# The end of a relation layer as one block in groups of four tiles, and half of its one-hots on ScalarE

## Chip, cores, metric

One core of a Trainium2 chip. The metric is the device time of one execution in microseconds (us).

## What is computed

A graph of 3125 nodes with 256 features and 50,000 edges sorted by destination goes through four layers, each with a residual: a graph attention network, experts with top-two gates, relation attention, and experts with softmax gates. The change is in the last two:

```python
# relation attention, on x = layernorm(x); 4 heads of 64
Q, K, V = (enh @ Wq + bq), (enh @ Wk + bk), (enh @ Wv + bv)      # enh = x + 0.1 * query_emb
scores = einsum('ehd,ehd->eh', Q[dst], K[src] + 0.2 * rel_w[relation]) / 8
w = softmax of scores over the edges of one dst
agg = segment_sum(w * V[src], dst)
msgs = where(deg > 0, agg, V)
out = layernorm(msgs @ Wo + bo + x) * gamma + beta
# experts, on x = layernorm(x + out); 8 experts
gate = softmax(x @ Wr + br)
y = sum over e of gate[e] * (relu(bn2(relu(bn1(x @ W1[e])) @ W2[e])) @ Wo[e] + bo[e])
```

## The kernel before

Nodes lie in 25 tiles of 128 (`NT`; D = 256, `KD` = 2 halves of it). `xs` holds x in SBUF throughout. Each engine's program is in order; semaphores join them; a block ends when all engines have ended, and `clear_semaphores` between the larger parts is a barrier of all engines. DMAs issued by one engine (here SP) start in the order in which they are issued.

`relation_attention` runs these blocks one after another. `project_relation` normalises x into `normed` (kept in SBUF), turns it on TensorE, and makes queries (SBUF) and a DRAM table of keys and values, in groups of four tiles. `gather_scores` gathers a table row for each edge, makes the scores and spills the value half to DRAM. `edge_softmax` turns scores to weights. `load_weights` (L1763) reads the values of all nodes back from the table into `msgs`. `aggregate` makes the sums: 416 chunks of 128 edges, four to a quad, 104 quads. Its reload (L1402), the rows and the one-hots go through a ring of four buffers. For a quad, SP reloads four chunks of rows; GpSimd multiplies three of them by their weights (L1412) and ScalarE the fourth, head by head (L1427), after it has copied the weights behind the rows (L1422); VectorE makes the four one-hots with one comparison (L1489); TensorE multiplies one-hot by rows, chunk by chunk, into one of eight PSUM banks (L1478); VectorE adds each result to its tile's sums (L1502), in one of two copies of the sums, which are added up at the end (L1512).

Then a block on VectorE alone divides the sums by the softmax denominators and puts V where a node has no edge (L3052 to L3062). `turn_and_project` turns `msgs` (L1691 on TensorE, L1736 on ScalarE), multiplies by Wo (L1703), and VectorE adds bias (L1663) and `normed` (L1666). The last block takes the row statistics of all tiles (L1553, L1556), the inverse root (ScalarE's Sqrt L1547 and VectorE's L1538 to L1542), normalises (L3087), and multiplies by gamma, adds beta and adds to `xs` (L3077, L3079), two thirds of the tiles on VectorE and one third on GpSimd.

After a clearing of semaphores, `feed_forward_all` takes `turn_and_project` again: statistics, normalising (L1642), turning, and scores for eight experts (L1703, with eight columns), while SP loads all expert weights and ten batch norm vectors (L1620, 4-byte pieces). A short block makes the gates and the batch norm's scale and bias; then `experts` runs, bound by TensorE, up to the end.

Of the kernel before, what the change touches and what calls it, by code (L numbers as in the profile page):

```python
# [13 lines left out]
P = 128  # L14
# [1349 lines left out]
def aggregate(nc, c, g, name, heads, width, spill, store, agg, kept=None, loads=()):  # L1364
# [12 lines left out]
    SUMS = agg.shape[1]  # L1377
    agg_flat = agg[:, :, :, :].rearrange("p s t w -> p (s t w)")
    with ExitStack() as s:
# [11 lines left out]
        extended = sem("extended")  # L1391
# [6 lines left out]
        with nc.Block() as block:  # L1398
# [24 lines left out]

# [59 lines left out]
            def _(v):  # L1483
                for n in range(SUMS):
                    nc.vector.memset(agg[:, n, :, :], 0.0).then_inc(zeroed, 1)
# [10 lines left out]
                def body(q, b):  # L1496
                    tiles = registers.of(q, b)
                    for k in range(K):
                        v.wait_ge(summed, q * K + k + 1)
                        wait_after(v, added, q * K + k + 1 - SUMS)  # L1500
                        place = agg_flat[:, bass.ds(tiles[k] * AW + k % SUMS * (NT * AW), AW)]
                        nc.vector.tensor_tensor(place, place, ps[:, (K * b + k) % BANKS, 0:AW], ALU.add).then_inc(added, 1)  # L1502
# [7 lines left out]
                for n in range(1, SUMS):  # L1510
                    v.wait_ge(added, quads * K + n - 1)
                    nc.vector.tensor_tensor(agg[:, 0, :, :], agg[:, 0, :, :], agg[:, n, :, :], ALU.add).then_inc(added, 1)  # L1512
# [1344 lines left out]
def project_relation(nc, c, t, g, w, x, normed, relation, relation_parts, resets, shift, query_parts, table):  # L2857
# [8 lines left out]
    groups = [(t0, min(B, NT - t0)) for t0 in range(0, NT, B)]  # L2866
    xT = sb("xT", [P, KD, NP])
# [10 lines left out]
    rounded, reduced = sem("rounded"), sem("reduced")  # L2878
# [6 lines left out]
    with nc.Block() as block:  # L2885
        @block.sync
        def _(sp):
# [6 lines left out]
            for i, (t0, n) in enumerate(groups):  # L2894
                sp.wait_ge(taken, 2 * (t0 + n))
                sp.dma_start(table.rearrange("(t p) n -> p t n", p=P)[:, t0:t0 + n, :],
                             kv[:, i % 2, 0:n, :]).then_inc(sent[i % 2], 16)
            for b in range(2):
# [110 lines left out]
def relation_attention(nc, c, g, w, xs, scratch):  # L3009
# [3 lines left out]
    with ExitStack() as s:  # L3013
# [3 lines left out]
        def sem(n):  # L3017
            return s.enter_context(nc.semaphore(f"r_{n}"))

        normed = sb("normed", [P, NT, D])  # L3020
# [9 lines left out]
        with ExitStack() as q:  # L3030
            query_parts = q.enter_context(nc.sbuf_tensor("r_query_parts", [P, NT, PARTS, D], BF16))
            with ExitStack() as t:
                project_relation(nc, c, t, g, w, xs, normed, relation, relation_parts, resets, shift, query_parts, table)
            gather_scores(nc, c, g, "r_a", table, spill, query_parts, D, H, D, store, relation=relation_parts)
        edge_softmax(nc, c, g, "r_b", H, store, False, 1.0 / C ** 0.5)
        msgs = sb("msgs", [P, NT, D])
        wo = sb("wo", [P, KD, D])
        rows3 = sb("rows3", [P, 3, D])
        load_weights(nc, "r_o", [(msgs[:, :, :], table.rearrange("(t p) n -> p t n", p=P)[:, :, D:2 * D])])
        with ExitStack() as a:  # L3040
            partial = a.enter_context(nc.sbuf_tensor("r_agg", [P, 2, NT, D + H + 1], F32))
            agg = partial[:, 0, :, :]
            aggregate(nc, c, g, "r_c", H, D, spill, store, partial)
            lone = a.enter_context(nc.sbuf_tensor("r_lone", [P, NT, 1], F32))
            recip = a.enter_context(nc.sbuf_tensor("r_recip", [P, NT, H], F32))
            fin = sem("fin")
            with nc.Block() as block:
                @block.vector
                def _(v):

                    step = Steps(nc, v, fin)
                    step.link(nc.vector.tensor_scalar(lone[:, :, :], agg[:, :, D + H:D + H + 1], -1.0, 1.0,  # L3052
                                                      ALU.mult, ALU.add))
                    step.link(nc.vector.tensor_tensor(recip[:, :, :], agg[:, :, D:D + H],
                                                      lone[:, :, :].broadcast_to([P, NT, H]), ALU.add))
                    step.link(nc.vector.reciprocal(recip[:, :, :], recip[:, :, :]))
                    step.mark(nc.vector.tensor_tensor(msgs[:, :, :], msgs[:, :, :],
                                                      lone[:, :, :].broadcast_to([P, NT, D]), ALU.mult))
                    part = agg[:, :, 0:D].rearrange("p t (h c) -> p t h c", h=H)
                    step.link(nc.vector.tensor_tensor(part, part, recip[:, :, :].unsqueeze(3).broadcast_to([P, NT, H, C]),  # L3060
                                                      ALU.mult))
                    step.link(nc.vector.tensor_tensor(msgs[:, :, :], msgs[:, :, :], agg[:, :, 0:D], ALU.add))  # L3062
        mT = sb("mT", [P, KD, NP])
        final = sb("final", [P, NT, D])
        turn_and_project(nc, c, "r_m", msgs, mT, False, loads=[
            (wo[:, :, :], by_halves(w["L1_gnn_Wo"])), (rows3[:, 0, :], spread_row(w["L1_gnn_bo"])),
            (rows3[:, 1, :], spread_row(w["L1_gnn_gamma"])), (rows3[:, 2, :], spread_row(w["L1_gnn_beta"]))],
            projections=[(wo, rows3[:, 0, :], normed, final, None)])
        stats, moments, rstd = sb("stats", [P, NT, 6]), sb("moments", [P, NT, 2]), sb("rstd", [P, NT])
        last_norm, asked, rooted = sem("last_norm"), sem("asked"), sem("rooted")  # L3070
        normalized, pool_rows = sem("normalized"), sem("pool_rows")
        SPLIT = 2 * NT // 3

        def scale_and_add(ns, step, t0, t1):

            for row, op in ((1, ALU.mult), (2, ALU.add)):
                step.link(ns.tensor_tensor(final[:, t0:t1, :], final[:, t0:t1, :],  # L3077
                                           rows3[:, row, :].unsqueeze(1).broadcast_to([P, t1 - t0, D]), op))
            step.link(ns.tensor_tensor(xs[:, t0:t1, :], xs[:, t0:t1, :], final[:, t0:t1, :], ALU.add))  # L3079

        with nc.Block() as block:
            @block.vector
            def _(v):
                step = Steps(nc, v, last_norm)
                row_statistics(nc, v, step, final, stats, moments, rstd, asked, rooted)
                for t in range(NT):
                    step.mark(nc.vector.tensor_scalar(final[:, t, :], final[:, t, :], moments[:, t, 0:1],  # L3087
                                                      rstd[:, t:t + 1], ALU.subtract, ALU.mult))
                v.wait_ge(last_norm, step.n)
                v.sem_inc(normalized, 1)  # L3090
                scale_and_add(nc.vector, step, 0, SPLIT)
                v.wait_ge(pool_rows, 3)

            @block.gpsimd
# [413 lines left out]
```

## Time and profile before

| | us |
|---|---|
| median of three runs (3743.4 to 3754.8) | 3753.74 |
| the profiled execution's own time | 3750.18 |
| its span, first to last instruction | 3748.3 |
| TensorE busy in the span (67%) | 2506.3 |
| VectorE busy (61%) | 2290.9 |
| ScalarE busy (30%) | 1137.8 |
| GpSimd busy (49%) | 1851.3 |

The profile is of one execution. Its times run from the span's start. The engines are PE (TensorE; PEld its weight loads), DVE (VectorE), ACT (ScalarE), POOL (GpSimd) and SP. An fp32 matmul shows as two passes, so eight records are four matmuls; a transpose shows as one. Consecutive instructions of one engine overlap a little, so the length of one is more than the distance to the next. What stands in brackets is the idle time before the instruction and what ended it. A row of the windows view gives the stretch, its length, busy us and records of PE, PEld, DVE, ACT and POOL, then the clock granted to TensorE (1.00 is full speed), the share of the DMA engines and GB/s.

### The profile page before, as it was taken

Reading aid. Unit: us, or ns where it says so; the run is one execution under the profiler, and the core shown is the slowest. Engines: PE = TensorE matmul, PEld = TensorE weight load, DVE = VectorE, ACT = ScalarE, POOL = GpSimd, SP = SyncE. Lnnn points to the kernel's source line nnn. Section 1 sums busy time; section 2 is a strip of 40 time slices with the busy share of each in tenths; the row PEclk is TensorE's granted clock in tenths of the full one; section 3 lists DMA queues with packets and bytes.
Section 4 is the critical chain, followed back from the end, with each engine's and each line's share of the span. In section 5 each row is a group of like instructions: output and inputs, shape, how many; then the busy total and the mean of one; then the engine's idle time right before and its main releaser. Section 6 shows DMA issues by size and latency. Waiting matters only on the chain. (4 is left out here: it accounts for less than half of the span.)

```text
span 3748.3 us, 48394 instructions
## 1 busy us (share of the span) xinstructions
PE 2506.3 (67%) x11025; PEld 1592.6 (42%) x11026; DVE 2290.9 (61%) x6196; ACT 1137.8 (30%) x2873; POOL 1851.3 (49%) x1909
## 2 busy tenths in 40 slices
PE   0455665533565551699975878888728852999998
PEld 0333443322443330466653533333316542656556
DVE  5467777757776547244436668788779988233333
ACT  0233343213554551355541210000014420222323
POOL 1277777337777753477710167777619942000000
PEclk9777787766887876799987965555559986899999
DMA  2655566314445541322231179999927732100000
GB/s 79 131 150 156 156 155 158 62 47 130 133 126 123 133 101 40 83 33 33 58 36 45 52 260 353 354 354 351 318 85 220 221 110 76 5 1 0 0 0 34
DMA packets 375079, 464.95 MB, mean 124 GB/s; under 512 B 98832, under 2 KB 314918, under 8 KB 374782
## 3 DMA queue, kind: packets, MB, share of 16 engines
q0 software_dynamic: 82944, 223.79, 22.8%
q1 hardware_dynamic: 265528, 215.57, 19.1%
q10 hardware_dynamic: 26438, 23.66, 2.0%
q8 instruction: 66, 1.08, 0.1%
q14 instruction: 103, 0.84, 0.1%
HBM read 370.35 MB, written 92.51 MB: 123 GB/s over the span
## 5 line engine op out<-in xcount | busy, mean ns | idle before, releaser
L2508 POOL DMA_INDIRECT c_a_rows<-table,g_src_col x832 | 809.5, 973 | 353.4 <-issue 236.8
L2635 PE MATMUL c_a_psA<-c_a_rows,c_a_onehot 128*128 128x273 f32 (+1 forms) x1664 | 522.5, 451 | 98.8 <-ACT c_a_rows L2567 75.9
L1099 POOL DMA_INDIRECT r_a_rows<-table,r_a_slot x416 | 394.1, 947 | 128.4 <-issue 101.1
L2397 DVE TENSOR_TENSOR c_agg<-c_agg,c_a_psA 128x273 f32 (+1 forms) x832 | 355.4, 427 | 118.9 <-PE c_a_psA L2635 84.9
L2635 PEld LDWEIGHTS c_a_psA<-c_a_rows,c_a_onehot 128*128 128x128 f32 x1664 | 322.7, 214 | 222.0 <-ACT c_a_rows L2567 124.9
L1129 PE MATMUL r_a_psE<-r_query_parts,r_a_onehotT 128*128 x1248 | 341.9, 412 | 102.8 <-DVE r_store L1064 91.3
L2557 ACT ACTIVATE c_a_onehot<-iota,g_lane_col 128x128 f32<-128x128 f32 x832 | 265.7, 390 | 304.1 <-PE c_a_psA L2635 278.9
L2508 POOL DMA_INDIRECT t_a_rows<-table,g_src_col x288 | 272.9, 948 | 142.8 <-issue 85.1
L3328 DVE SCALAR_TENSOR_TENSOR xs<-l_e_psY,l_gate,xs 128x256 f32 (+1 forms) x200 | 83.5, 477 | 345.2 <-PE l_e_psY L3268 344.9
L1412 POOL TENSOR_TENSOR r_c_rows<-r_c_rows,r_store 128x256 f32<-128x256 f32 x312 | 231.9, 774 | 107.0 <-DMA r_c_rows<-spill 105.6
L3289 ACT ACTIVATE l_e_hidden<-l_e_psH,l_bias,l_scale 128x512 f32<-128x512 f32 (+1 forms) x224 | 162.8, 732 | 358.7 <-PE l_e_psH L3256 358.3
L1478 PE MATMUL r_c_psA<-r_c_rows,r_c_onehot 128*128 128x261 f32 x832 | 211.5, 397 | 64.5 <-DVE r_c_onehot L1489 28.2
L1478 PEld LDWEIGHTS r_c_psA<-r_c_rows,r_c_onehot 128*128 128x128 f32 x832 | 150.8, 191 | 125.2 <-DVE r_agg L1502 76.5
L1129 PEld LDWEIGHTS r_a_psE<-r_query_parts,r_a_onehotT 128*128 128x128 bf16 x1248 | 121.1, 120 | 171.5 <-issue 118.1
L3256 PE MATMUL l_e_psH<-l_xT,l_w 128*128 (+2 forms) x448 | 182.1, 552 | 7.6 <-PEq L3402 7.4
L3256 PE MATMUL l_e_psH<-l_e_hidden,l_w 128*128 128x512 f32 (+1 forms) x448 | 181.1, 547 | 0.0
L3268 PE MATMUL l_e_psY<-l_wo,l_e_hidden 128*128 128x256 f32 x800 | 180.7, 379 | 0.0
L2387 DVE TENSOR_TENSOR c_a_rows<-c_a_rows 128x256 f32<-128x256 f32 x416 | 170.0, 419 | 2.6 <-ACT c_a_rows L2590 1.2
L1502 DVE TENSOR_TENSOR r_agg<-r_agg,r_c_psA 128x261 f32 x416 | 158.8, 421 | 15.9 <-PE r_c_psA L1478 13.4
L3268 PEld LDWEIGHTS l_e_psY<-l_wo,l_e_hidden 128*128 128x128 f32 x800 | 151.4, 190 | 38.3 <-issue 10.3
L1354 ACT ACTIVATE r_b_val<-r_b_ps 104x512 f32<-104x512 f32 x4 | 2.4, 597 | 541.2 <-PE r_b_ps L1314 541.2
L916 PE MATMUL t_a_beside_psY<-f_w,t_a_beside_hidden 128*128 128x256 f32 x640 | 152.7, 389 | 9.1 <-ACT t_a_beside_hidden L925 9.1
(607 smaller groups left out, 4368.9 us busy)
## 6 DMA issues: line engine op xcount, KB each, us to landing
spill<-r_a_rows SPq DMA_DIRECT2D x104, 512.0 KB, 6.4
r_c_rows<-spill SPq DMA_DIRECT2D x104, 512.0 KB, 4.7
c_a_lanes<-g_lane_rows SPq DMA_DIRECT2D x104, 128.0 KB, 3.8
c_a_rows<-table,g_src_col POOLq DMA_INDIRECT x832
g_marks<-c_a_onehotT SPq DMA_DIRECT2D x104, 128.0 KB, 3.7
c_a_onehotT<-g_marks SPq DMA_DIRECT2D x104, 128.0 KB, 2.5
r_a_onehotT<-g_marks ACTq DMA_DIRECT2D x104, 128.0 KB
t_a_lanes<-g_lane_rows SPq DMA_DIRECT2D x72, 128.0 KB
```

What stands on the lines that cost most here:

```text
L1099: nc.gpsimd.indirect_dma_start(out=rows[:, b, k, :], out_offset=None, in_=table[:, :], in_offset=bass.IndirectOffsetOnAxis(ap=slot[:, b, k ...
L1129: last = nc.tensor.matmul(psE[:, h, n, i * NV:(i + 1) * NV], onehotT[:, b, k, :], nodes_flat[:, bass.ds(tiles[k] * (PARTS * NV) + part * N ...
L1412: last = nc.gpsimd.tensor_tensor(per_head, per_head, store_flat[:, bass.ds((q * K + k) * W, heads)].unsqueeze(2) .broadcast_to([P, heads, ...
L1478: nc.tensor.matmul(ps[:, (K * b + k) % BANKS, 0:AW], onehot[:, b, k, :], weighted, start=True, stop=True).then_inc(summed, 1)
L2387: nc.vector.tensor_tensor(per_head, per_head, mine[:, width:width + H].unsqueeze(2) .broadcast_to([P, H, width // H]), ALU.mult).then_inc( ...
L2397: nc.vector.tensor_tensor(place, place, psA[:, n % BANKS, 0:RW], ALU.add).then_inc(added, 1)
L2508: nc.gpsimd.indirect_dma_start(out=rows[:, q % RQ, k, 0:width + H], out_offset=None, in_=table[:, :], in_offset=bass.IndirectOffsetOnAxis( ...
L2557: nc.scalar.activation(onehot[:, q % RING, k, :], c.iota[:, :], ACT.Abs, bias=g.lane[:, chunk:chunk + 1], scale=-1.0).then_inc(measured, 1)
L2635: nc.tensor.matmul(psA[:, n % BANKS, 0:RW], onehot[:, q % RING, k, :], rows[:, q % RQ, k, :], start=True, stop=True).then_inc(summed, 1)
L3256: last = nc.tensor.matmul(psA[:, banks[layer] + m, 0:tiles * P], weights[:, e, k, m * P:(m + 1) * P], src, start=(k == 0), stop=(k == inpu ...
L3268: last = nc.tensor.matmul(psB[:, e % 2, t // 2, (t % 2) * D:(t % 2 + 1) * D], bufs[-1][:, e % 2, k, t * P:(t + 1) * P], last_w[:, e, k, :] ...
L3289: nc.scalar.activation(bufs[layer][:, e % 2, m, 0:tiles * P], psA[:, banks[layer] + m, 0:tiles * P], func, bias=bias[:, e, m:m + 1], scale ...
```

## The change

The load block goes; `normed` is no longer kept in SBUF but stored to DRAM group by group in `project_relation`; the sums are two tensors of their own, `sums` outliving the layer; in `aggregate`, VectorE makes the first two one-hots of a quad (`BY_VECTOR = 2`) and ScalarE the other two, as Relu(1 - |lane - column|). A new `relation_end`, between two clearings of semaphores, does everything from the division to the gates in one block, in seven groups of four tiles (the last of one), each engine with its own written order. `relation_and_experts` calls it and then `experts`.

```diff
@@ aggregate, ScalarE
                     wait_after(act, summed, K * (q + 1 - RING))
                     nc.scalar.activation(rows[:, b, :, width:AW], store[:, bass.ds(q * K, K), :], ACT.Copy)
+                    for k in range(BY_VECTOR, K):
+                        nc.scalar.activation(onehot[:, b, k, :], c.iota[:, :], ACT.Abs,
+                                             bias=g.lane[:, bass.ds(q * K + k, 1)], scale=-1.0).then_inc(measured, 1)
+                    act.wait_ge(measured, (K - BY_VECTOR) * (q + 1))
+                    nc.scalar.activation(onehot[:, b, BY_VECTOR:K, :], onehot[:, b, BY_VECTOR:K, :], ACT.Relu, bias=1.0,
+                                         scale=-1.0)
                     act.wait_ge(loaded[b], round_of(q, b) + 16)
@@ aggregate, VectorE
-                        onehot[:, b, :, :], c.iota[:, :].unsqueeze(1).broadcast_to([P, K, P]),
-                        g.lane[:, bass.ds(q * K, K)].unsqueeze(2).broadcast_to([P, K, P]),
+                        onehot[:, b, 0:BY_VECTOR, :], c.iota[:, :].unsqueeze(1).broadcast_to([P, BY_VECTOR, P]),
+                        g.lane[:, bass.ds(q * K, BY_VECTOR)].unsqueeze(2).broadcast_to([P, BY_VECTOR, P]),
@@ project_relation, SP
             for i, (t0, n) in enumerate(groups):
+                sp.wait_ge(ready, t0 + n)
+                sp.dma_start(normed_d[:, t0:t0 + n, :], normed[:, t0:t0 + n, :]).then_inc(kept, 16)
                 sp.wait_ge(taken, 2 * (t0 + n))
@@ relation_attention
-        load_weights(nc, "r_o", [(msgs[:, :, :], table.rearrange("(t p) n -> p t n", p=P)[:, :, D:2 * D])])
...
+        aggregate(nc, c, g, "r_c", H, D, spill, store, (sums, more_sums))
@@ relation_end (new), SP
+            fetch_msgs(0)
+            for dst, source in small_loads:
...
+            fetch_final(0)
+            fetch_msgs(1)
+            for i in range(1, RN):
+                fetch_final(i)
+            for dst, source in bn_loads:
...
+            for i in range(RM, G):
+                fetch_msgs(i)
+                if i + 1 >= RN and i + 1 < G:
+                    fetch_final(i + 1)
+                for dst, source in weight_loads[(i - RM) * each:(i - RM + 1) * each]:
...
@@ VectorE: join = scalar_tensor_tensor(sums, msgs, lone) per tile; take = two adds of psP and final (normed), then
@@ measure; add_rows = xs + final, then measure; measure = bn_stats and bn_aggr per tile, inverse root, offset
+            for i in range(G + 2):
+                if i < G:
+                    join(i)
+                if 0 <= i - 1 < G:
+                    take(i - 1)
+                if 0 <= i - 2:
+                    add_rows(i - 2)
@@ GpSimd: divide = sums * recip; gain = final * gamma; shift = xs + beta, a group each
+            for i in range(G):
+                if i + 2 < G:
+                    divide(i + 2)
+                gain(i)
+                if i + 1 < G:
+                    shift(i + 1)
@@ TensorE: project and score have the bias as a matmul with a row of ones
+            for i in range(G + 2):
+                if i < G:
+                    turn(i)
...
+                    project(i)
+                if i >= 2:
+                    turn_last(i - 2)
+                    score(i - 2)
@@ ScalarE: copy = two halves of a group; normalize = Sqrt, then four Identity of a tile; normalize_last = the
@@ same for the second norm, then two copies of the turned halves
+            for i in range(G + 2):
+                if i < G:
+                    copy(i)
+                if 0 <= i - 1 < G:
+                    normalize(i - 1)
+                if i >= 2:
+                    normalize_last(i - 2)
```

## Rows read from the trace of the kernel before

**Rows 1.** Timeline around the loading block: start us, length us, engine, line.

```profile
2773.05 0.38 SPq L1763 DMA_DIRECT2D r_msgs<-table  x1
2785.39 2.65 SPq L1402 DMA_DIRECT2D r_c_rows<-spill  x4
...
2789.76 1.76 POOL L1412 TENSOR_TENSOR r_c_rows<-r_c_rows,r_store 128x256 f32<-128x256 f32 x3 [83.25 <-DMA r_c_rows<-spill]
```

**Rows 2.** Timeline, two rounds of one buffer in the loop of the sums.

```profile
2905.28 1.06 ACT L1427 ACTIVATE r_c_rows<-r_c_rows,r_store 128x64 f32<-128x64 f32 x4 [1.19 <-DMA r_c_rows<-spill]
2905.29 2.03 PE L1478 MATMUL r_c_psA<-r_c_rows,r_c_onehot 128*128 128x261 f32 x8 [0.43 <-POOL r_c_rows L1412]
2905.34 2.20 POOL L1412 TENSOR_TENSOR r_c_rows<-r_c_rows,r_store 128x256 f32<-128x256 f32 x3 [0.18 <-DMA r_c_rows<-spill]
...
2906.26 0.20 ACT L1422 ACTIVATE r_c_rows<-r_store 128x20 f32 x1
2906.48 1.43 DVE L1502 TENSOR_TENSOR r_agg<-r_agg,r_c_psA 128x261 f32 x4
...
2914.71 2.03 PE L1478 MATMUL r_c_psA<-r_c_rows,r_c_onehot 128*128 128x261 f32 x8 [0.25 <-DVE r_agg L1502]
```

**Rows 3.** DMA issues in 2830 to 3040: KB each, median us to landing.

```profile
r_c_rows<-spill SPq DMA_DIRECT2D x88, 512.0 KB, 4.8
```

**Rows 4.** VectorE's groups by line, 2700 to 3050: busy us, mean ns.

```profile
L1489 DVE TENSOR_TENSOR r_c_onehot<-iota,g_lane_col 128x512 f32<-128x512 f32 x104 | 86.4, 832 | 0.0
```

**Rows 5.** Timeline of ScalarE in the sums of an earlier layer.

```profile
899.68 1.28 ACT L2557 ACTIVATE c_a_onehot<-iota,g_lane_col 128x128 f32<-128x128 f32 x4 [3.79 <-PE c_a_psA L2635]
901.00 0.63 ACT L2560 ACTIVATE c_a_onehot<-c_a_onehot 128x512 f32<-128x512 f32 x1
901.53 0.89 ACT L2567 ACTIVATE c_a_rows<-c_a_rows 128x256 f32<-128x256 f32 x2
```

**Rows 6.** Timeline from the end of the sums to the experts.

```profile
3055.52 0.18 DVE L3052 TENSOR_SCALAR r_lone<-r_agg 128x25 f32<-128x25 f32 x1 [0.33 <-PEq L1398]
...
3083.37 5.12 PE L1703 MATMUL r_m_psP<-r_wo,r_mT 128*128 128x256 f32 x16 [1.93 <-DMA r_rows<-in_L_gnn_beta]
...
3088.32 1.04 PE L1691 MATMUL r_m_psX<-ident,r_msgs 128*128 128x128 f32 x8
...
3089.20 3.62 PE L1703 MATMUL r_m_psP<-r_wo,r_mT 128*128 128x256 f32 x16
...
3111.59 8.26 DVE L1553 BATCH_NORM_STATS2 r_stats<-r_final 128x6 f32<-128x256 f32 x25 [0.32 <-PEq L1610]
...
3122.20 0.32 DVE L1538 RECIPROCAL r_rstd<-r_rstd 128x25 f32<-128x25 f32 x1 [0.35 <-ACT r_rstd L1547]
...
3150.25 9.14 DVE L3079 TENSOR_TENSOR xs<-xs,r_final 128x4096 f32<-128x4096 f32 x1
3163.34 0.38 SPq L1616 DMA_DIRECT2D l_wr<-in_L_ffn_Wr  x1
...
3182.05 0.67 SPq L1620 DMA_DIRECT2D l_bn<-in_L_ffn_b  x1
...
3183.41 1.95 PE L1691 MATMUL l_n_psX<-ident,l_n_normed 128*128 128x128 f32 x8
...
3184.54 0.60 ACT L1736 ACTIVATE l_xT<-l_n_psX 128x512 f32<-128x512 f32 x1 [3.56 <-PE l_n_psX L1691]
...
3185.15 3.42 PE L1703 MATMUL l_n_psP<-l_wr,l_xT 128*128 128x8 f32 x16
...
3197.49 1.18 SPq L1620 DMA_DIRECT2D l_bn<-in_L_ffn_v  x1
...
3215.63 8.95 PE L3256 MATMUL l_e_psH<-l_xT,l_w 128*128 128x512 f32 x16 [7.44 <-PEq L3402]
```

**Rows 7.** Windows: busy us of each engine, granted clock (PEclk), DMA share.

```profile
3088.10:3099.00 10.90, 10.90 (x64) 9.76 (x63) 8.00 (x20) 3.25 (x6) 0.00 (x0) 1.00 0.00 0
3190.00:3200.00 10.00, 10.00 (x50) 10.00 (x49) 3.01 (x14) 2.36 (x5) 0.00 (x0) 0.50 0.90 6
```

More of the change, by code:

```diff
@@ L1376, in aggregate @@
     store_flat = store[:, :, :].rearrange("p c w -> p (c w)") if kept is None else None
-    SUMS = agg.shape[1]
-    agg_flat = agg[:, :, :, :].rearrange("p s t w -> p (s t w)")
+    SUMS = len(agg)
+    agg_flat = [part[:, :, :].rearrange("p t w -> p (t w)") for part in agg]
     with ExitStack() as s:
@@ L2854, in _, with project_relation @@
                     load_rows(sp, x_again, again, back)
-def project_relation(nc, c, t, g, w, x, normed, relation, relation_parts, resets, shift, query_parts, table):
+def project_relation(nc, c, t, g, w, x, normed_d, relation, relation_parts, resets, shift, query_parts, table):
     def sb(n, shape, dt=F32):
@@ L2866, in project_relation @@
     groups = [(t0, min(B, NT - t0)) for t0 in range(0, NT, B)]
+    normed = sb("normed", [P, NT, D])
     xT = sb("xT", [P, KD, NP])
@@ L2897, in _ @@
                              kv[:, i % 2, 0:n, :]).then_inc(sent[i % 2], 16)
+            sp.wait_ge(kept, 16 * len(groups))
             for b in range(2):
@@ L3032, in relation_attention @@
             with ExitStack() as t:
-                project_relation(nc, c, t, g, w, xs, normed, relation, relation_parts, resets, shift, query_parts, table)
+                project_relation(nc, c, t, g, w, xs, normed_d, relation, relation_parts, resets, shift, query_parts, table)
             gather_scores(nc, c, g, "r_a", table, spill, query_parts, D, H, D, store, relation=relation_parts)
         edge_softmax(nc, c, g, "r_b", H, store, False, 1.0 / C ** 0.5)
-        msgs = sb("msgs", [P, NT, D])
@@ L3037, in relation_attention @@
-        wo = sb("wo", [P, KD, D])
-        rows3 = sb("rows3", [P, 3, D])
-        load_weights(nc, "r_o", [(msgs[:, :, :], table.rearrange("(t p) n -> p t n", p=P)[:, :, D:2 * D])])
[L3040 to L3069, printed above, removed]
@@ L3081, in relation_attention @@
[L3081 to L3094, printed above, removed]
-            def _(pool):
-                pool.wait_ge(normalized, 1)
-                scale_and_add(nc.gpsimd, Steps(nc, pool, pool_rows), SPLIT, NT)
-            @block.scalar
-            def _(act):
-                take_root(nc, act, moments[:, :, 1], rstd[:, :], asked, rooted)
+        more_sums = sb("more_sums", [P, NT, D + H + 1])
@@ L3366, in feed_forward_top_two, with relation_and_experts @@
         experts(nc, c, "f_e", xT, xs, gate, [(w1, ACT.Gelu, None, b1)], w2, b2, ready_y=y, late_y=y_late)
-def feed_forward_all(nc, c, w, xs):
-    E = 8
-    eps = 0.001
+def relation_and_experts(nc, c, g, w, xs, scratch):
+    E, H = 8, 4
+    table = scratch["table"][0:NP * 2 * D].rearrange("(n w) -> n w", w=2 * D)
+    normed_d = scratch["normed"].rearrange("(p t n) -> p t n", p=P, n=D)
     with ExitStack() as s:
@@ L3375, in sb @@
             return s.enter_context(nc.sbuf_tensor(f"l_{n}", shape, dt))
-        def sem(n):
-            return s.enter_context(nc.semaphore(f"l_{n}"))
+        sums = s.enter_context(nc.sbuf_tensor("r_sums", [P, NT, D + H + 1], F32))
+        relation_attention(nc, c, g, w, scratch, xs, sums, normed_d)
+        clear_semaphores(nc)
         xT = sb("xT", [P, KD, NP])
         gate = sb("gate", [P, NT, E])
-        wr = sb("wr", [P, KD, E])
-        br = sb("br", [P, E])
         w1, w2, wo = (sb(n, [P, E, KD, D]) for n in ("w1", "w2", "wo"))
@@ L3429, in feed_forward_all @@
+                bn_loads.append((bn[:, layer, k, :, :], w[f"L1_ffn_{n}"].rearrange("e (m p) -> p e m", p=P)))
+        with ExitStack() as end:
+            relation_end(nc, c, end, w, xs, sums, normed_d, table, weight_loads, bn_loads, bn, scale, bias, xT, gate)
+        clear_semaphores(nc)
         experts(nc, c, "l_e", xT, xs, gate,
```

294 lines of the change are left out of this document (241 added, 53 removed).

## The prediction

> **What bounds the kernel now.** I looked first at the slices of the page, then at the timeline around the relation layer, because the diff touches only that layer and the start of the last expert layer. Three stretches matter. The first is a block that only loads `msgs`: it is issued at 2773.05 and the sums issue their first reload at 2785.39 [rows 1]. Nothing else runs in it, so its 12.3 us are on the path.
>
> The second is the loop of the sums, 104 quads. Two rounds through one ring buffer are 9.42 us apart for four quads (2905.29 and 2914.71), so a quad takes 2.36 us [rows 2]. The reader is to see that no engine is full: TensorE works 2.03, GpSimd 2.20, VectorE 1.43 for its adds and 0.83 for its one-hots [rows 2, 4], while one reload lands 4.8 us after issue [rows 3]. Buffer b of four is reloaded when TensorE has used it, then GpSimd weighs it, then TensorE uses it again: 2.03 + 4.8 + 2.20 + about 0.4 of handoffs = 9.4 = 4 x 2.36. So the ring's latency sets the pace, with GpSimd (2.20 plus the small gap before it) and VectorE (2.26) only a little behind.
>
> The third goes from the first instruction after the sums (3055.52) to the first expert matmul (3215.63): 160.1 us [rows 6], in which one engine works and the others wait. VectorE does the passes over all 25 tiles one by one, TensorE is used in two short stretches, the second at half its clock (0.50 granted, [rows 7]).
>
> **The change, part by part.**
>
> 1. The load block goes; `msgs` is read per group later. Minus 12.3 us. What could return of it is the fetch of group 0, which is in part 4.
>
> 2. The kept `normed` rows are stored to DRAM in the projection block, seven issues on SP and 3.3 MB more, each group of 512 KB like the reload that lands in 4.8 us [rows 3]. Behind it on SP is the store of keys and values, which waits for later work of the same group, so nothing waits for SP. Behind the last one only a one-tile store follows. I take 0; the other end is one landing, 4.8 us, if its completion ended last.
>
> 3. The sums. VectorE builds two one-hots rather than four; ScalarE builds the other two with two Abs and one Relu. VectorE falls from 2.26 to about 1.9 per quad, but it did not set the pace. What can reach the ring is GpSimd: three weighings took 1.76 while no one-hot ran beside them [rows 1] and 2.20 in the loop [rows 2], so 0.44 is lost beside the one-hot, and half of the one-hot should give back 0.2. In the ring that is 0.2/4 = 0.05 per quad, 5 us over 104 quads; if GpSimd's own work were the bound it would be 0.2 x 104 = 21 us. The ring closes at this pace, so I take 5, with 0 and 21 as ends.
>
> The new work must fit on ScalarE. In the earlier layers four Abs of the same shape take 1.28 and the Relu over four one-hots 0.63 [rows 5]. Half of each is 0.64 + 0.42 (a fixed part stays). Before them stand the four scalings, which start 0.98 ahead of the copy, and the copy at 0.20 [rows 2]. Sum: 0.98 + 0.20 + 0.64 + 0.42 = 2.24 of 2.31. It fits by 0.07. The new work waits for nothing but the buffer, which is free 4.8 us before its reload lands, so I cost it at nothing; if that cover is gone, each further 0.1 us costs 10 us. I come back to this as a rival.
>
> The port between GpSimd and VectorE: rows 1 and 2 show the 0.44. The Trainium skill, page "SBUF — State Buffer", section "SBUF: two separate sides", says that a VectorE operation with two SBUF inputs and a GpSimd operation lock each other out for a whole instruction. By that rule a shorter VectorE operation gives back its whole shortening in each quad, which would be the 21 us end, if nothing else closed the loop.
>
> 4. The end in one block. It is bracketed by two clearings of semaphores; one is to be seen from 3159.39 (3150.25 + 9.14) to 3163.34, 3.95 us [rows 6]; so 7.9 us for two. Inside, I follow group by group, X(i) being the moment at which ScalarE has copied group i's turned sums. Prices for four tiles: turning (8 passes) 1.04 at the full clock, 1.95 at half; copying after the last turn 0.3 + 0.6; projecting with the bias as a third matmul, 24 passes instead of 16, 3.62 x 1.5 = 5.4 to 5.12 x 1.5 = 7.7; scoring 3.42 x 1.5 = 5.1 at half clock [rows 6, 7], about 3 at full clock by the ratio of the turns; ScalarE's normalising of four rows 2 x 0.89 = 1.75 [rows 5]. A measurement on VectorE is 4/25 of 8.26 = 1.3 for statistics, then up to 2.35 until the reciprocal for 25 tiles and, I estimate, 0.9 for four (0.35 of it the wait for the root), then five or six small operations at 0.2 to 0.3, so 1.3: 3.5 in all [rows 6]. Join and take are about 1.5 each (1.43 for four adds of this size, [rows 2]). The addition to `xs` is a quarter of 9.14 = 2.3 beside GpSimd, 1.1 without it; 1.7.
>
> The engines' sums per group are about 12 us for VectorE (1.5 + 1.5 + 3.5 + 1.7 + 3.5) and 11 to 19 for TensorE. But the orders are written out, and ScalarE copies group i+1 ahead of the root for group i, while TensorE scores group i-2 ahead of turning group i+1. So a loop closes: from X: root and first measurement's end 1.6, addition 1.7, second measurement 3.5 = X + 6.8; normalise 1.75, X + 8.6; turn 1.3; copy 0.9; score 4.2 (between the clocks); next turn 1.95; copy 0.9: X + 17.9. The projection of group i+1 lies beside the first 8.6. I take 18 per group. The weight loads and the later `msgs` lie beside that.
>
> Start: `msgs` of group 0 lands at about 4.6, join 1.7, turn 1.95, copy 0.9: X(0) = 9. Project 7.4, turn and copy group 1: X(1) = 18.5. For group 2, its `msgs` is issued behind ten loads of 4-byte pieces. Before, these took from 3182.05 to about 3198.7 [rows 6] to issue. Part of that waited behind the weights; without it about 12, and the data some 15. So `msgs` of group 2 comes at about 24.5, near TensorE's own 25.5: X(2) = 29. Then X(3) = 47, X(4) = 65, X(5) = 83, and X(6) = 99.4, as group 6 is one tile. The tail after X(6) is the second measurements, turns and scores of groups 4, 5 and 6, then the gates with ScalarE's exponential: 6.8 + 1.75 + 2.2 for group 4, then 6.7 for group 5's measurement, 1.75 + 1.5 + 0.9 + 4.3 for its score, 2.3 for group 6, 5.1 for gates: 33. So the block is 133 us. End part: 7.9 + 133 = 141, instead of 160.1: minus 19.
>
> Sum: 12.3 + 5 + 19 = 36.5. Against the profiled execution's own 3750.2 (span 3748.3, 1.9 around it) that is 3713.7. This execution is 3.5 below the median of the three runs, 3753.7, which would give 3717. I say 3715.
>
> **Rivals.**
>
> A, the forecast: the loop TensorE-ScalarE-VectorE of 18 us sets the end block; 3715. Its own range is 3700 to 3728 (a loop of 16 to 20, sums 0 to 10).
>
> B, VectorE alone sets the block. Then a group costs 12 to 13 rather than 18: four loops give 20, the tail some 6, sums perhaps up to 21 rather than 5. 3715 - 26 = 3689, down to 3675. For it: the clock is 1.00 as soon as wide matmuls run (3088 to 3099, [rows 7]). Against: scoring is still ahead of turning.
>
> C, TensorE at half clock through the block (0.50 in 3190 to 3200, with turns and narrow scores as here). Projecting is then 2 x 5.4 = 10.8, longer than the 8.6 beside it, and the loop is 10.8 + 1.95 + 0.9 + 5.1 + 1.95 + 0.9 = 21.6: 4 x 3.6 + 4 for start and tail = 18 more, 3733; if VectorE and GpSimd also lengthen each other, or VectorE waits for late `msgs`, up to 3742.
>
> D, slower: ScalarE becomes the bound of the sums. Its order has two places where it waits for a semaphore (the buffer, its own Abs); if each costs the 0.35 that a root's answer costs VectorE [rows 6], a quad takes 2.24 + 0.70 = 2.94, and 104 x (2.94 - 2.36) = 60 us, less the 31 of the other parts and without the 5: 3780. The kernel becomes slower by over 0.3% (11 us) only from 2.77 us per quad on. Against it: Abs, Relu and the scaling behind them in the earlier layers the Relu starts 0.04 after the last Abs, that wait included, and the scaling starts 0.1 before the Relu ends [rows 5].
> The Trainium skill, page "ScalarE: Activation LUTs", section "Rules for kernel authors", budgets about 0.3 us per ACTIVATE and 0.83 ns per element. An estimate by it is 3.05 us of ScalarE per quad, so 72 us more in the sums and 3792; it speaks against this change. The rows, with 0.32 per Abs against its 0.41, do not bear it out for instructions back to back.
>
> E, the gains are real but eaten: C together with a ScalarE period of 2.45 in the sums (+9 and without the 5): 3747, no change.
>
> **Chances.** A 0.45, B 0.20, C 0.22, D 0.07, E 0.06. The range reaches over A, most of B and C: 3680 to 3742. A measurement of this kernel can tell about 0.3%, 11 us, from no change: faster is A, B and C less a little, 0.86; same 0.07; slower 0.07.
>
> **What would show it.** The reload of the sums follows the softmax within 1 us. The loop of the sums has a period of 2.31 per quad, with GpSimd's mean weighing at 0.67 or so rather than 0.73, and ScalarE over 0.9 busy. In the end block, ScalarE's wait before the root is for `r_end_psX` of the next group, VectorE waits for ScalarE's root about 5 us in each group, joins stand 18 us apart, and TensorE's clock lies between 0.5 and 1. The block is 133 us long. I am wrong if the clearings cost more than 4 each, if the joins stand 12 or 22 apart, or if ScalarE is what TensorE waits for in the sums.

## The result and the profile after

The changed kernel takes 3745.91 us (median of 15 runs, 3738.45 to 3752.49), the kernel before beside it 3753.54 (15 runs). The ratio is 0.9983, 95% interval 0.9975 to 0.9990: 0.17% or 6 to 8 us faster, within what I had called no change, and outside my range of 3680 to 3742.

The profiled execution took 3744.05 us, its span 3742.2. First the timeline around the block that was removed (start us, length us, engine, line, as in [rows 1]).

```profile
2762.51 3.94 DVE L1305 COPY r_store<-r_b_ps 128x416 f32<-128x416 f32 x5 [2.99 <-PE r_b_ps L1346]
...
2766.72 2.64 SPq L1403 DMA_DIRECT2D r_c_rows<-spill  x4
```

The first reload of the sums follows the softmax by 0.3 us; before, the loading block stood in front of it, 12.3 us from its issue to the reload [rows 1]. Next the groups of the sums' loop in 2881 to 3025, of 61 quads (busy us, mean ns, idle before), and the same stretch in a window.

```profile
L1413 POOL TENSOR_TENSOR r_c_rows<-r_c_rows,r_store 128x256 f32<-128x256 f32 x183 | 114.6, 653 | 27.3 <-DMA r_c_rows<-spill 26.8
...
L1433 ACT ACTIVATE r_c_rows<-r_c_rows,r_store 128x64 f32<-128x64 f32 x244 | 64.7, 335 | 9.8 <-DMA r_c_rows<-spill 9.0
...
L1425 ACT ACTIVATE r_c_onehot<-iota,g_lane_col 128x128 f32<-128x128 f32 x120 | 40.9, 388 | 0.0
L1495 DVE TENSOR_TENSOR r_c_onehot<-iota,g_lane_col 128x256 f32<-128x256 f32 x60 | 30.2, 503 | 0.0
```

The window's columns are busy us (and instructions) of TensorE, its weight loads, VectorE, ScalarE and GpSimd, then granted clock, DMA share and GB/s.

```profile
2881.00:3025.00 144.00, 125.29 (x496) 89.04 (x496) 121.25 (x308) 129.46 (x485) 114.64 (x183) 1.00 0.74 218
```

The one-hot on VectorE takes 503 ns rather than 832 [rows 4]; ScalarE is busy 129.5 of 144 us, 0.90 or 2.12 per quad. From the first matmul to the last addition the loop is 244.7 us, 2.35 per quad; before it was 248.4.

Then the bounds of the end block.

```profile
3025.62 6.96 DVE L1518 TENSOR_TENSOR r_sums<-r_sums,r_more_sums 128x6525 f32<-128x6525 f32 x1
3036.01 0.40 SPq L3094 DMA_DIRECT2D r_end_msgs<-table  x1
...
3205.23 0.37 DVE L3203 TENSOR_TENSOR l_gate<-l_gate,r_end_top 128x200 f32<-128x200 f32 x1
...
3209.33 2.90 PE L3496 MATMUL l_e_psH<-l_xT,l_w 128*128 128x512 f32 x3 [6.66 <-PEq L3673]
```

I call "end part" the time from the end of the sums' last addition to the first expert matmul. Here it is 3209.33 - 3032.58 = 176.8 us: 3.4 and 3.7 for the clearings, 169.6 for the block. Before it was 160.4 [rows 6, with the 0.33 of idle ahead of them]. The block's own steps, X(i) as in the prediction (ScalarE has copied group i), came at 11.4, 26.5, 41.6, 66.1, 89.9, 113.4 and 135.4 us after the block's start, and a tail of 34.2 follows. A "cycle" is the time from one X to the next. I had X(2) at 29 and steps of 18.

One cycle, from X(3) = 3102.09 to X(4) = 3125.92, engines together.

```profile
3101.49 0.60 ACT L3302 ACTIVATE r_end_mT<-r_end_psX 128x512 f32<-128x512 f32 x1 [0.20 <-PE r_end_psX L3245]
...
3102.14 1.22 PE L3256 MATMUL r_end_psP<-r_end_flat,ones 1*128 1x256 f32 x2 [0.69 <-ACT r_end_mT L3302]
...
3103.28 2.08 PE L3258 MATMUL r_end_psP<-r_end_wo,r_end_mT 128*128 128x256 f32 x4
...
3105.58 2.34 POOL L3222 TENSOR_TENSOR r_end_final<-r_end_final,r_end_gamma 128x1024 f32<-128x1024 f32 x1 [17.33 <-ACT r_end_final L3316]
...
3106.42 1.53 DVE L3143 TENSOR_SCALAR r_end_moments<-r_end_moments 128x4 f32<-128x4 f32 x1
...
3107.88 2.34 POOL L3215 TENSOR_TENSOR xs<-xs,r_end_beta 128x1024 f32<-128x1024 f32 x1
...
3108.49 1.75 DVE L3128 TENSOR_TENSOR r_end_moments<-r_end_moments,r_end_rstd 128x4 f32<-128x4 f32 x1
...
3110.18 1.90 POOL L3210 TENSOR_TENSOR r_sums<-r_sums,r_end_recip 128x1024 f32<-128x1024 f32 x1
3110.27 1.82 DVE L3129 TENSOR_TENSOR r_end_moments<-r_end_moments,r_end_rstd 128x4 f32<-128x4 f32 x1
3112.13 0.17 DVE L3130 TENSOR_SCALAR r_end_moments<-r_end_moments 128x4 f32<-128x4 f32 x1
...
3112.73 2.08 ACT L3324 ACTIVATE r_end_normed<-xs,r_end_offset,r_end_rstd 128x256 f32<-128x256 f32 x4 [4.49 <-DVE r_end_offset L3145]
3112.74 2.08 PE L3258 MATMUL r_end_psP<-r_end_wo,r_end_mT 128*128 128x256 f32 x4
...
3114.86 1.97 PE L3269 MATMUL r_end_psX<-ident,r_end_normed 128*128 128x128 f32 x8
...
3117.52 0.59 PE L3277 MATMUL r_end_psG<-r_end_flat,ones 1*128 1x8 f32 x2 [0.69 <-ACT l_xT L3328]
...
3123.33 1.95 PE L3245 MATMUL r_end_psX<-ident,r_sums 128*128 128x128 f32 x8
```

Three things are to be seen. TensorE ends projecting at 3114.82, 12.7 after X. ScalarE ends normalising at 3114.81: both paths to the turn at 3114.86 are equally long, where I had 8.6 for the one and 5.4 to 7.7 for the other. And three of VectorE's operations on four numbers take 1.53, 1.75 and 1.82 us rather than 0.17: they end at 3107.95, 3110.24 and 3112.09, and GpSimd's three operations end at 3107.92, 3110.22 and 3112.08. Not every small operation is held: the reciprocal (L3127) took 0.18 and the second step of the statistics (L3140) 0.38 while a GpSimd operation ran. Granted clock and busy time in three such stretches:

```profile
3102.00:3126.00 24.00, 22.44 (x65) 15.48 (x65) 14.51 (x37) 7.02 (x16) 6.50 (x3) 0.50 0.31 99
3126.00:3150.00 24.00, 22.63 (x65) 16.07 (x66) 13.63 (x40) 6.85 (x15) 5.21 (x3) 0.50 0.45 153
3150.00:3174.00 24.00, 22.93 (x63) 15.51 (x62) 13.64 (x40) 7.39 (x17) 4.65 (x2) 0.50 0.00 1
```

TensorE works nearly all the time, at 1.2 GHz. Joins stand 23.8 apart (L3153 at 3088.79 and 3112.62); 22 was named as a sign of being wrong.

### The profile page after: what moved, and what is told of

Read it like the earlier page. It is cut to its first block and busy times, and to the rows that moved or that the text cites. A ratio compares the mean times of both kernels' runs of the same rounds, so it can differ in the third digit from the quotient of the medians.

```text
span 3742.2 us, 49356 instructions
## 1 busy us (share of the span) xinstructions
PE 2582.6 (69%) x11125; PEld 1631.0 (44%) x11126; DVE 2239.4 (60%) x6196; ACT 1264.2 (34%) x3246; POOL 1838.2 (49%) x1927
## 5 line engine op out<-in xcount | busy, mean ns | idle before, releaser
L1413 POOL TENSOR_TENSOR r_c_rows<-r_c_rows,r_store 128x256 f32<-128x256 f32 x312 | 201.3, 673 | 121.2 <-DMA r_c_rows<-spill 120.5
L3508 PEld LDWEIGHTS l_e_psY<-l_wo,l_e_hidden 128*128 128x128 f32 x800 | 151.4, 190 | 38.3 <-issue 10.3
L2654 PE MATMUL c_a_psZ<-ident,c_a_z 128*128 128x128 f32 (+1 forms) x39 | 14.1, 430 | 208.1 <-DVE c_a_z L2421 208.1
```

The lines of the kernel that those rows point to most:

```text
L1413: last = nc.gpsimd.tensor_tensor(per_head, per_head, store_flat[:, bass.ds((q * K + k) * W, heads)].unsqueeze(2) .broadcast_to([P, heads, ...
L3508: last = nc.tensor.matmul(psB[:, e % 2, t // 2, (t % 2) * D:(t % 2 + 1) * D], bufs[-1][:, e % 2, k, t * P:(t + 1) * P], last_w[:, e, k, :] ...
```

## The experiments

Three theories are named in what was expected. Theory 1: TensorE's own work at its half clock sets the cycle of 23.8 us. Rival 2: the chain through ScalarE's roots and VectorE's measurements sets it, and TensorE only fills the time. Theory 3: a small operation of VectorE waits for the end of the GpSimd operation that runs.

All kernels start from the changed one; the letter and number in front of a name (e4, e11) are used below. "Ratio" is to the kernel before on the same chip; the changed kernel's is 0.9983. An end part comes from the one profiled execution of each kernel.

**Undo one-hots on ScalarE (e4).**

```
-        BY_VECTOR = 2
+        BY_VECTOR = 4
-                    for k in range(BY_VECTOR, K):
-                        nc.scalar.activation(onehot[:, b, k, :], c.iota[:, :], ACT.Abs,
...
-                    nc.scalar.activation(onehot[:, b, BY_VECTOR:K, :], onehot[:, b, BY_VECTOR:K, :], ACT.Relu, bias=1.0,
...
```

> The changed kernel with all four one-hots of a quad made by VectorE again, and none by ScalarE; nothing else. If the half one-hots are what took the sums' loop from 248.4 to 244.7 us, it is 248.4 again (2.39 us per quad), GpSimd's mean weighing 0.77 rather than 0.67, and the kernel is 3.7 slower than the changed one. Rival: ScalarE, which is now near full, costs as much in some quads as the port gives back, and the loop stays at 244 to 246 or is shorter.

Ratio 1.0004 (0.9993 to 1.0015). The loop took 251.1 us instead of 244.7. GpSimd's weighing in its loop:

```profile
L1413 POOL TENSOR_TENSOR r_c_rows<-r_c_rows,r_store 128x256 f32<-128x256 f32 x187 | 134.8, 748 | 14.2 <-DMA r_c_rows<-spill 13.7
```

748 ns rather than 653. The rival is out: with half the one-hots on ScalarE the loop takes 243.2 to 244.7 us in the profiles of all twelve kernels that have it so, and with all on VectorE 251.1 here and 248.4 in the kernel before. So they are worth about 4 to 8 us (8 in the ratios too), more than the expected 3.7. The end part, whose code is untouched, was 170.9 here against 176.8, so that much it varies from one execution to another. Of that, 2.1 us come at the first join (X(0) at 9.3, not 11.4), which stood beside an operation of GpSimd in the changed kernel's profile (4.65 us rather than 2.74), and about 4 in two cycles whose scoring ran in part at the full clock (21.8 and 21.6 rather than 23.8 and 23.5):

```profile
3122.74 0.38 PE L3271 MATMUL r_end_psG<-r_end_flat,ones 1*128 1x8 f32 x2 [0.69 <-ACT l_xT L3322]
3123.06 0.61 PE L3273 MATMUL r_end_psG<-r_end_wr,l_xT 128*128 128x8 f32 x4
```

**Load block back (e11).**

```
+            unused = u.enter_context(nc.sbuf_tensor("r_unused", [P, NT, D], F32))
+            load_weights(nc, "r_o", [(unused[:, :, :], table.rearrange("(t p) n -> p t n", p=P)[:, :, D:2 * D])])
```

> The changed kernel with a block that loads the value rows again between the softmax and the sums, as the kernel before has it (the rows loaded there are not used; the end block still fetches its own). If that block's 12.3 us were all gained, the kernel is 12.3 slower than the changed one, 3756 to 3758, ratio to the kernel before 1.0015. Rival: the sums' first reload or the ring's start hid part of it, so that it costs 6 or less.

Ratio 1.0023 (1.0012 to 1.0035), 15 us slower than the changed kernel by the ratios, 8 to 22 by their intervals. The block itself:

```profile
2763.63 0.39 SPq L1769 DMA_DIRECT2D r_unused<-table  x1
2775.87 2.65 SPq L1403 DMA_DIRECT2D r_c_rows<-spill  x4
```

12.2 us, and the ratios leave no room for the rival's 6 or less. End part 170.6.

**No bias matmuls (e1).** The kernel leaves both biases out of the result.

```
-                    nc.tensor.matmul(out, c.ones[0:1, :], flat[:, 0:D], start=True, stop=False)
...
-                    nc.tensor.matmul(psG[:, t, :], c.ones[0:1, :], flat[:, D:D + E], start=True, stop=False)
```

> The changed kernel without the two matmuls per tile that carry a bias from a row of ones (the biases bo and br are left out of the result). Theory 1, TensorE at its half clock sets the end block's cycle of 23.8 us: projecting a tile falls from 3.15 to 2.1 and scoring one from 1.47 to 1.0, so the cycle is 23.8 - 4 x 1.05 - 4 x 0.47 = 17.7 and the block, 169.6, falls by 4 x 6.1 + 8 for the start + 3 for the tail = 35, to about 135; kernel 3710. If these matmuls, which use one row of the array, are also what holds the granted clock at 0.50, it rises and projecting four tiles takes 3.6: the cycle is then 14 to 16 and the block 115 to 125. Rival 2, the chain of roots between ScalarE and VectorE sets the cycle and TensorE only fills the time: the cycle stays 22 to 24, the block above 160, kernel 3740 or more.

Ratio 0.9939 (0.9920 to 0.9958). End part 154.1 and a cycle of 21.5, not 17.7. The cycle after X(3) = 3094.91:

```profile
3094.96 5.22 PE L3257 MATMUL r_end_psP<-r_end_wo,r_end_mT 128*128 128x256 f32 x16 [0.69 <-ACT r_end_mT L3300]
...
3099.24 1.53 DVE L3143 TENSOR_SCALAR r_end_moments<-r_end_moments 128x4 f32<-128x4 f32 x1
...
3101.32 1.74 DVE L3128 TENSOR_TENSOR r_end_moments<-r_end_moments,r_end_rstd 128x4 f32<-128x4 f32 x1
3103.00 1.90 POOL L3210 TENSOR_TENSOR r_sums<-r_sums,r_end_recip 128x1024 f32<-128x1024 f32 x1
3103.10 1.82 DVE L3129 TENSOR_TENSOR r_end_moments<-r_end_moments,r_end_rstd 128x4 f32<-128x4 f32 x1
...
3107.70 1.97 PE L3268 MATMUL r_end_psX<-ident,r_end_normed 128*128 128x128 f32 x8 [7.51 <-ACT r_end_normed L3322]
```

Projecting ends 5.3 after X, yet the turn starts 12.8 after X as before; TensorE now waits 7.5 us for ScalarE's rows. In the cycle only the scoring got shorter (5.9 to 3.6); the start gained more, X(2) came at 32.9 rather than 41.6 (39.5 in e4 and e11). So theory 1 alone does not hold (cycle 17.7, or 14 to 16), nor does rival 2 (a block above 160; it was 146.9).

**Bias matmuls on 128 rows (e2, and e10 for the projection alone).**

```
+            nc.gpsimd.memset(even[:, :], 1.0 / P).then_inc(evened, 1)
...
-                    nc.tensor.matmul(out, c.ones[0:1, :], flat[:, 0:D], start=True, stop=False)
+                    nc.tensor.matmul(out, even[:, :], flat[:, 0:D], start=True, stop=False)
```

> The changed kernel with the bias matmuls made over 128 rows (the bias in every row, against a matrix of 1/128) rather than over one row: the same number of matmuls and passes. If work on one row of the array is what holds the granted clock at 0.50, it rises to 1.00 in the projections, four tiles take about 24 passes at the full clock = 5.4 rather than 12.6, and the block falls by 30 or more to about 140. If the clock does not depend on the rows, the cycle stays at 23.8 and the block at 170 within 3.

> e2_bias_on_128_rows with the scoring's bias matmuls back on one row; only the projection's are on 128. If each row of one-row matmuls matters where it stands, the clock rises in the projections as in e2 (four tiles in about 7.5 to 8.5 us rather than 12.6) and the end part, from the last addition of the sums to the first expert matmul, is e2's 164 within 4. Rival: one-row matmuls anywhere in the cycle hold the clock at 0.50; then it is the changed kernel's 171 to 177.

Ratios 0.9958 (0.9944 to 0.9972) and 0.9975 (0.9963 to 0.9986), end parts 164.0 and 166.6. Projection in the first of them, with the same 24 passes as in the changed kernel:

```profile
3097.12 1.22 PE L3259 MATMUL r_end_psP<-r_end_flat,r_end_even 128*128 128x256 f32 x2 [0.69 <-ACT r_end_mT L3306]
3098.14 1.92 PE L3261 MATMUL r_end_psP<-r_end_wo,r_end_mT 128*128 128x256 f32 x4
3099.84 0.90 PE L3259 MATMUL r_end_psP<-r_end_flat,r_end_even 128*128 128x256 f32 x2
3100.58 1.03 PE L3261 MATMUL r_end_psP<-r_end_wo,r_end_mT 128*128 128x256 f32 x4
```

```profile
3102.00:3126.00 24.00, 16.97 (x68) 14.57 (x67) 15.30 (x38) 6.84 (x14) 7.35 (x4) 0.64 0.33 110
```

The clock doubles within the second tile and the four take 7.1 us instead of 12.7. With the scoring's bias back on one row (e10) they take 7.1 to 8.4. So in a projection that starts at 1.2 GHz it is the one-row matmuls that keep the clock there: in no profile did a projection of four tiles with one-row matmuls rise to the full clock while it ran, and every one with 128 rows or without the bias that began at 1.2 GHz did.

One-row matmuls do not by themselves bring a high clock down at once. In e4 and e11 the projection of group 1, and in e13 that of group 2, began at the full clock and ran through at 1.00 in 6.8 us, with the one-row matmuls in it and TensorE busy 6.79 of 6.80 us in e4. In the changed kernel the projection of group 2 began at the full clock too and was back at 1.2 GHz for its last two tiles (10.3 us for the four); so did one in e3 and another in e13. Before all of them stood work at 1.2 GHz, a turn and a gap of 0.7 us, as before those that stayed low. What decides it is open.

The end parts gained 7 and 4 us against the 171 of e4 and e11, not the 30 expected, and e10's ratio overlaps the changed kernel's. The reason is that of the run before: the turn still starts 12.8 after X, behind ScalarE.

**GpSimd's work in pieces (e7 without bias matmuls, e13 with them).**

```
-                nc.gpsimd.tensor_tensor(xs[:, t0:t0 + n, :], xs[:, t0:t0 + n, :],
-                                        beta[:, :].unsqueeze(1).broadcast_to([P, n, D]), ALU.add).then_inc(shifted, 1)
+                for t in range(t0, t0 + n):
+                    nc.gpsimd.tensor_tensor(xs[:, t, :], xs[:, t, :], beta[:, :], ALU.add).then_inc(shifted, 1)
```

The other two operations are cut in the same way.

> The kernel without bias matmuls (e1_no_bias_matmuls; both biases left out of the result) with GpSimd's three operations of 1.9 to 2.4 us per group of the end block cut into one per tile of about 0.55; same work. In e1 three operations of VectorE on four numbers took 1.5, 1.7 and 1.8 us instead of 0.17, each until an operation of GpSimd ended, and the cycle was 21.5. Theory 3 (each waits for the end of the GpSimd operation that runs): they take at most 0.7 each, the second measurement is 2 to 4 shorter and the cycle 18 to 19.5; block 12 to 18 shorter than e1, kernel about 3712. Rival (what counts is how much GpSimd works beside VectorE, not in what pieces): more of VectorE's small operations are hit, their sum and the cycle stay within 1 us of e1.

> The changed kernel with GpSimd's operations one per tile and nothing else. In the changed kernel VectorE's stalls behind GpSimd are as long as in e1 (three of 1.5 to 1.8 us in the second measurement), but if TensorE's own work sets the cycle of 23.8 they are not on its path: cycle 23.8 and end part 171 to 177 as before. Rival: they are on a path that TensorE waits for; then the end part is 8 shorter, as it was between e1 and e7.

Without bias matmuls: ratio 0.9928 (0.9911 to 0.9945), end part 146.4 instead of 154.1. The cycle is 19.2 rather than 21.5, and the turn starts 10.6 after X rather than 12.8. VectorE's seven small operations of a measurement took 26 us in the whole block instead of 33. So theory 3 holds for those that are held at all: they wait for the operation of GpSimd that runs, not for its work as a whole. The expected 12 to 18 was too much; 7.7 came, and only the profiles show it, as the intervals of the two ratios overlap.

With bias matmuls: ratio 0.9970 (0.9960 to 0.9980), an interval that overlaps the changed kernel's. Normalising ended 9.5 to 10.5 after X, projecting still 12.7, and the turn started 12.5 after X: the middle cycles of 21.0 and 21.4 stand against 21.8 and 21.6 in the two other executions, e4 and e11, whose scoring there ran at the full clock for the most part. The end part of 162.8 was nevertheless 8 shorter than theirs, the number of the rival and not the 171 to 177 expected. Of the 8, 2 came in the start, 2.3 in the first full cycle (22.3 instead of 24.6, its turn at 11.2 rather than 13.6), 1 in the middle cycles, 1.9 in the last and 0.8 in the tail. In the first full cycle projecting had ended before normalising because that projection ran at the full clock here, so not all of its gain is that of the pieces.

**TensorE's order (e3).**

```
+            turn(0)
...
-                    turn(i)
...
                     project(i)
...
                     turn_last(i - 2)
+                if i + 1 < G:
+                    turn(i + 1)
+                if i >= 2:
                     score(i - 2)
```

> The changed kernel with TensorE's order in the end block written so that the turn of group i+1 comes ahead of the scoring of group i-2; nothing else. Theory 1 (TensorE is full with its own 22.4 of 23.8 us): only the two gaps of 0.7 in which it waits for ScalarE's copies can be filled, so the cycle falls by 1.4 at most and the block by 5 to 9, to 161 to 165. Rival 2 (the loop of my prediction, through copy, roots, normalising and back to TensorE, sets the cycle): the loop loses scoring 5.9 and turning 1.95, the cycle falls to 16 to 18 and the block by over 25.

Ratio 0.9953 (0.9938 to 0.9969), end part 158.2, 12 to 19 shorter: more than theory 1 allows, less than rival 2. TensorE was busy 48.00 of 48 us in 3102 to 3150, with a clock of 0.57, so that here it sets the pace.

**Everything together.** Two ways to take the bias off one row, with the new order, then in pieces. e6 and e8 add bo with GpSimd:

```
+                pool.wait_ge(final_in[i % RN], 16 * (i // RN + 1))
+                mine = final[:, i % RN, 0:n, :]
+                nc.gpsimd.tensor_tensor(mine, mine, flat[:, 0:D].unsqueeze(1).broadcast_to([P, n, D]),
+                                        ALU.add).then_inc(biased, 1)
```

e9 joins e2, e3 and the pieces, and e12 moves a loop of SP behind the last group's loads:

```
+                if i == G - 1:
+                    for dst, source in bn_loads:
+                        sp.dma_start(dst, source, allow_slow_non_contiguous=True).then_inc(bn_in, 16)
```

> The whole computation, the bias bo added by GpSimd to the kept rows, br by VectorE before the gates, no bias matmuls, and TensorE's turn of group i+1 ahead of the scoring of group i-2. The loop through copy, roots and normalising loses scoring (3.6) and turning (1.95) against e1, less about 2.4 more of GpSimd beside VectorE: cycle 16 to 18, end part 154 - 18 = 136 and the kernel about 3708. If VectorE (about 15 of work in e1's 21.5) is slowed by GpSimd's fourth operation as much as the order gives, the cycle stays at 20 and the end part at 150.

> e6 with GpSimd's operations one per tile. By theory 3 the small operations of VectorE lose 0.7 at most rather than up to 2.4 each: the cycle is 2 to 3 below e6's, 14 to 15, and the end part about 125; kernel about 3698. By its rival it equals e6 within 1 us per cycle.

> The whole computation with the bias matmuls on 128 rows (e2), TensorE's new order (e3) and GpSimd's operations one per tile. TensorE has 17 us of work per group at e2's clock and 23 at half clock. If the clock rises as in e2, cycle 17 to 19, end part 140 to 148, kernel about 3712; if the fuller order keeps it at half, 23 and no better than e3's 158.

> e9 with the ten loads of 4-byte pieces issued after the last group's rows instead of before those of group 2. In e9 VectorE waited 8.9 us for group 2's rows, which were issued behind them at 61.0 - 37.8 = 23 us into the block. If that wait is on the path the end part falls by 6 to 9, from 130 to 121 to 124, and the kernel to about 3700. Rival: TensorE and the first projections, at half clock, set the start; then it falls by 2 at most; or the loads come too late for the scale factors and the last gates wait for them.

The cycle is the mean of the three from X(2) to X(5).

| kernel | ratio (95%) | cycle | end part |
|---|---|---|---|
| changed | 0.9983 (0.9975 to 0.9990) | 23.9 | 176.8 |
| e6 bias on GpSimd, order | 0.9927 (0.9908 to 0.9947) | 18.9 | 152.1 |
| e8 the same in pieces | 0.9889 (0.9872 to 0.9905) | 15.3 | 136.5 |
| e9 bias on 128 rows, order, pieces | 0.9896 (0.9880 to 0.9913) | 14.9 | 130.1 |
| e12 e9, small loads last | 0.9867 (0.9850 to 0.9885) | 15.5 | 124.1 |

e6 was slower than the 16 to 18 first expected: GpSimd's fourth operation of 2.3 us held a fourth of VectorE's small ones (2.27 us rather than 0.17); in pieces that went. One measurement in e8, behind pieces of 0.7:

```profile
3116.63 0.74 DVE L3129 TENSOR_TENSOR r_end_moments<-r_end_moments,r_end_rstd 128x4 f32<-128x4 f32 x1
3116.64 2.75 POOL L3220 TENSOR_TENSOR xs<-xs,r_end_beta 128x256 f32<-128x256 f32 x4
...
3117.41 0.65 DVE L3130 TENSOR_TENSOR r_end_moments<-r_end_moments,r_end_rstd 128x4 f32<-128x4 f32 x1
```

The cycle of e8 came out as expected and its end part did not (136.5, not 125); VectorE's join of group 2 waited 9.4 us there for its rows. e9 did better than expected (130.1, not 140 to 148). There too the join of group 2 waited behind the ten small loads, which e12 moves:

```profile
3065.27 1.67 DVE L3155 SCALAR_TENSOR_TENSOR r_sums<-r_end_msgs,r_end_lone,r_sums 128x256 f32<-128x256 f32 x4 [8.93 <-DMA r_end_msgs<-table]
```

The end part fell by 6, as expected. e12 has a median of 3697.32 us (4 runs) against 3748.46, 1.3% below the kernel before and 1.2% below the changed one.

## Why the prediction was wrong, step by step

1. Load block, minus 12.3: right. 12.3 in the two profiles, 12.2 when put back.
2. Storing the normed rows at 0: right. From the start of the projection block to the first load of the gathering block it took 92.7 us before and 92.6 after.
3. Sums, minus 5: right within its bounds. 248.4 to 244.7 (3.7) between the two profiles, 6.4 between the changed kernel and the one with its one-hots undone. ScalarE has 0.90 of the loop and did not become its bound (rival D). GpSimd's weighing fell to 0.65, where 0.67 was forecast. Three weighings got 0.29 us shorter (3 x 95 ns), nearly all of the 0.33 that VectorE's one-hots got shorter and more than the 0.2 I took; yet the loop gained only 0.04 to 0.06 per quad, as the ring closes it.
4. The clearings, 7.9: measured 7.2.
5. The block, 133: wrong, measured 169.6. This is the step that failed, at "I take 18 per group". By its parts: X(2) came 12.6 late (41.6, not 29), the four steps to X(6) took 93.8 instead of 70.4, and the tail 34.2 instead of 33; 12.6 + 23.4 + 1.2 = 37. The start has the same cause as the cycle: X(0) was 2.4 late, and the two projections behind it took 12.7 us each, not 7.4.

Inside the cycle two terms were mis-sized. "The projection of group i+1 lies beside the first 8.6": it took 12.7, where I had 5.4 to 7.7. The upper price was no price at the half clock: the row of 5.12 us behind it ran only its first half there (granted 0.50 up to 3086.0, 0.95 after), and at 1.2 GHz throughout four tiles take 4 x 2.1 = 8.4 without a bias. The one-row matmuls added 3.15 - 2.1 = 1.05 us per tile and held the clock at 1.2 GHz. And "second measurement 3.5": it took from 3104.57 to 3112.70, 8.1, since GpSimd's three operations stood in front of VectorE's small ones. I had priced GpSimd beside VectorE for the addition, and only there. Behind the turn, scoring took 5.9, not 4.2. With both terms at 12.7, the cycle is 12.8 + 1.97 (turn) + 0.7 + 5.9 + 1.95 + 0.7 (the two copies' gaps) = 24.0, measured 23.8.

That the two terms tie is why single edits gave so little in the cycle: no bias matmuls left the turn at 12.8 after X, and pieces alone left it at 12.5 in the middle cycles. Pieces and no bias matmuls moved it to 10.6. The Trainium skill, page "SBUF — State Buffer", section "SBUF: two separate sides", which I had applied only to the sums, states the second term: a VectorE operation with two SBUF inputs, or in a two-port mode, and one of GpSimd exclude each other until the whole instruction ends. The trace agrees: three ends within 0.03 us.

Of the rivals, C had the mechanism for TensorE but priced it at 21.6 per cycle and only 4 us for start and tail, hence 3733; its start alone was 12.6. B, VectorE as the bound at 12 to 13, is what e8, e9 and e12 come near, at 15, with VectorE busy 0.89 to 0.93 of the middle of the block. E had the right sum, for another reason: ScalarE ate nothing.

Together: -12.3 for the load block, -0.2 for the ring's start, -3.7 for the loop and +16.4 for the end part (176.8 less 160.4) give 0 between these two executions, in line with 1656.4 and 1656.0 from the relation layer's start to the end of the span. The two spans differ by 6.1 us, but 5.7 of these lie ahead of the relation layer (it starts at 2091.92 and 2086.24), in code that the change does not touch; over all the profiled executions that start lies between 2082.8 and 2092.6. So the difference between two single executions says nothing here. The medians of 15 runs differ by 7.6. With the end parts of 170.9 and 170.6 of the two executions with the same end code the sum is about -6, so the profiled one has a long end part. The end block, which was to give 19 us, costs 10 to 16.

## What to carry to other kernels

When stages are put side by side, a path that was short alone has to be priced with its neighbours: each GpSimd operation issued beside a chain of small VectorE operations can hold one of them until it ends, so keep such operations short or elsewhere. When an edit on the longest path moves nothing, look at which other path ends at the same moment, and take both away in one run. A bias brought in by a matmul of one row is not a cheap third matmul: here it cost half as much as the projection of the tile, and the clock with it.

## What the runs showed of the hardware that was not expected

- One-row matmuls (1x256) in a projection kept the granted clock at 0.50 with TensorE busy 22.6 of 24 us. The same passes on 128 rows ran at 1.00 from the second tile on, with TensorE busy 17.0 of 24. The Trainium skill, page "TensorE: Matmul & The Clock Gate", section "What's actually happening", says that activity releases the half clock. The traces agree for work on 128 rows; the changed kernel's busier engine stayed at 1.2 GHz. A projection with one-row matmuls that began at the full clock could keep it, as three did (6.8 us).
- With the one-row matmuls kept, two other executions with the same end code, and the one in pieces, ran two or three of their scorings wholly or mostly at the full clock after such a projection (3.4 to 4.2 us for four tiles rather than 5.8). Why the profiled changed kernel did not is open.
- ScalarE's eight operations per quad of the sums (two Abs, one Relu, four scalings, one copy) took 2.12 us, where I had added 2.24 from parts.
